# Sigmoid attention: four heads' scores in 32-row fp32r tiles, with stacks made on the chip

## What was changed

The input is split once into two fp32r halves instead of three bf16 parts, and is not sent through DRAM. A constant of zeros and ones (1 MB, loaded at the start, its k half multiplied by the signs) picks the rows: two matmuls for each half of 512 columns make one [128, 1024] stack of all four heads in PSUM, 32 rows a head, and VectorE copies it to SBUF. Scores of a head are one matmul of 32 rows. The causal area is cut into nine tiles of 512 columns a head; two heads share a PSUM slot, so each quad has 18 sigmoids of [128, 2, 512]. The stacks of the next quad go through the same three slots, between tiles 2 and 3 (q) and tiles 3 and 4 (k). One VectorE instruction masks the diagonals of all four heads. The sigmoid tiles have a ring of six, and the loops over quads are written out.

```diff
-PARTS = 3
...
+PARTS = 4
+ROWS = PARTS * DH1
+CUTS = [[(0, 0, 512)], [(0, 512, 512)], [(3, 384, 128), (1, 128, 384)], [(1, 512, 512)], [(2, 256, 256), (6, 768, 256)],
+        [(2, 512, 512)], [(3, 512, 512)], [(4, 512, 512)], [(7, 896, 128), (5, 640, 384)]]
+NT = len(CUTS)
+DIAGONALS = {0: 128, 2: 128, 4: 256, 7: 128, 8: 128}
+LOW_HALF_DONE = 4
+RING1 = 6
+BEHIND = 2
 MOVES = QUAD * QUAD
-PREPARE_AT = 12
...
+FILLS = [[(0, 0), (0, 1)], [(1, 0), (1, 1)], [(2, 0), (2, 1)], "q", [(3, 0)], [(3, 1)], "k", [(4, 0)], [(4, 1)],
+         [(5, 0), (5, 1)], [(6, 0), (6, 1)], [(7, 0), (7, 1)], [(8, 0), (8, 1)]]
+def sigmoid_slots():
+    at, before, users, free = {}, {}, {}, 0
+    fills = [(-1, "q"), (-1, "k")]
+    fills += [(s, unit) for s in range(QUADS) for what in FILLS for unit in ([what] if what in ("q", "k") else what)
+              if unit not in ("q", "k") or s < QUADS - 1]
+    for fill in fills:
+        slot = free % SLOTS
+        at[fill] = slot
+        if slot in users:
+            before[fill] = users[slot]
+        users[slot] = fill
+        free += 1
+    return at, before
+SIGMOID_SLOT_AT, SIGMOID_USED_BEFORE = sigmoid_slots()
...
-        a = [[z_t[:, (j * RING1 + n) * T:(j * RING1 + n + 1) * T] for n in range(RING1)] for j in range(QUAD)]
+        a = [z_t[:, n * 2 * T:(n + 1) * 2 * T].rearrange("p (j q) -> p j q", j=QUAD) for n in range(RING1)]
...
-        parts = [sb(f"part{n}", [P, B * T], BF16) for n in range(PARTS)]
...
+        xt_hi, xt_lo = sb("xt_hi", [P, B * T], F32R), sb("xt_lo", [P, B * T], F32R)
+        q_stack = [sb(f"q{n}", [P, T], F32R) for n in range(2)]
+        k_stack = [sb(f"k{n}", [P, T], F32R) for n in range(2)]
+        choice = sb("choice", [P, QUAD, 2, 2, P])
+        choose = sb("choose", [P, QUAD, 2, 2, P], F32R)
...
+            sp.dma_start(choice[:, :, :, :, :], choices).then_inc(small_loaded, 16)
...
-            def store(g):
...
-            def body(s, par):
...
-            def scores(s, par, at):
...
+            def slot_free(s, unit):
+                if (s, unit) not in SIGMOID_USED_BEFORE:
+                    return
+                t, user = SIGMOID_USED_BEFORE[s, unit]
+                if user in ("q", "k"):
+                    pe.wait_ge(stack_ready, (t + 1) * 2 + 1 + "qk".index(user))
+                else:
+                    pe.wait_ge(attn_ready, tile_number(t, user[0]) * 2 + user[1] + 1)
+            def stack(s, what):
+                slot_free(s - 1, what)
+                out = slots[SIGMOID_SLOT_AT[s - 1, what]]
+                b, hq, c = s // (QUADS // B), s % (QUADS // B), "qk".index(what)
+                for c0 in (0, HALF):
+                    at = slice(b * T + c0, b * T + c0 + HALF)
+                    pe.matmul(out[:, c0:c0 + HALF], choose[:, hq, c, 0, :], xt_hi[:, at], start=True, stop=False)
+                    m = pe.matmul(out[:, c0:c0 + HALF], choose[:, hq, c, 1, :], xt_lo[:, at], start=False, stop=True)
+                m.then_inc(stack_psum, 1)
+            def scores(s, units):
+                for unit in units:
+                    slot_free(s, unit)
+                t = units[0][0]
+                heads = [2 * pair + h for _, pair in units for h in range(2)]
+                col = 0
+                for i, q0, width in CUTS[t]:
+                    for j in heads:
+                        r = slice(j * ROWS, (j + 1) * ROWS)
+                        c0 = j % 2 * HALF + col
+                        m = pe.matmul(slots[SIGMOID_SLOT_AT[s, (t, j // 2)]][:, c0:c0 + width], k_stack[s % 2][r, i * P:(i + 1) * P],
+                                      q_stack[s % 2][r, q0:q0 + width], start=True, stop=True)
+                        if j % 2 and (i, q0, width) == CUTS[t][-1]:
+                            m.then_inc(scores_ready, 1)
+                    col += width
+            def weigh(s, t):
+                if t == 0:
                     pe.wait_ge(values_ready, s + 1)
-                if k == 0 and first(s):
...
+                    pe.wait_ge(acc_read[0], s)
+                if t == 1:
+                    pe.wait_ge(acc_read[1], s)
+                n = tile_number(s, t)
+                pe.wait_ge(attn_ready, 2 * n + 2)
+                if t in DIAGONALS:
+                    pe.wait_ge(masked_ready, masks_done(s, t))
+                col = 0
+                for i, q0, width in CUTS[t]:
+                    for j in range(QUAD):
+                        m = pe.matmul(acc[32 * j:32 * j + 32, q0:q0 + width], values[s % 2][:, i, j, :],
+                                      a[n % RING1][:, j, col:col + width], start=(i == 0), stop=True, skip_group_check=True)
+                    col += width
+                m.then_inc(steps_done, 1)
+            pe.wait_ge(choose_ready, 2)
+            pe.wait_ge(split_ready, GROUPS)
+            stack(0, "q")
+            stack(0, "k")
+            for s in range(QUADS):
+                pe.wait_ge(stack_ready, 2 * s + 2)
+                for what in FILLS:
+                    if what in ("q", "k"):
+                        if s < QUADS - 1:
+                            stack(s + 1, what)
+                        continue
+                    scores(s, what)
+                    t, pair = what[-1]
+                    if pair == 1 and tile_number(s, t) >= BEHIND:
+                        n = tile_number(s, t) - BEHIND
+                        weigh(n // NT, n % NT)
+            for t in range(NT - BEHIND, NT):
+                weigh(QUADS - 1, t)
...
-            def high_parts(g):
+            def split_high(g):
                 act.wait_ge(x2t_psum, g + 1)
-                nc.scalar.activation(parts[0][:, tokens(g)], bank_b[g], ACT.Copy).then_inc(high_ready, 1)
-                act.wait_ge(rest_ready, g + 1)
-                nc.scalar.activation(parts[1][:, tokens(g)], rest, ACT.Copy).then_inc(mid_ready, 1)
+                nc.scalar.activation(xt_hi[:, tokens(g)], bank_b[g], ACT.Copy).then_inc(x2t_high, 1)
...
-            def body(s):
...
+            split_high(2)
+            split_high(3)
+            def attention(s, t, pair):
+                n = tile_number(s, t)
+                act.wait_ge(scores_ready, 2 * n + pair + 1)
+                if pair == 0 and n >= RING1:
+                    act.wait_ge(steps_done, n - RING1 + 1)
+                nc.scalar.activation(a[n % RING1][:, 2 * pair:2 * pair + 2, :], slots[SIGMOID_SLOT_AT[s, (t, pair)]], ACT.Sigmoid,
+                                     scale=4.0 * DH1 ** -0.5).then_inc(attn_ready, 1)
+            for s in range(QUADS):
+                for t in range(NT):
+                    for pair in range(2):
+                        attention(s, t, pair)
...
-            def low_parts(g):
...
+            def split_low(g):
+                dve.wait_ge(x2t_high, g + 1)
+                nc.vector.tensor_tensor(xt_lo[:, tokens(g)], bank_b[g], xt_hi[:, tokens(g)].bitcast(F32),
+                                        ALU.subtract).then_inc(split_ready, 1)
...
+            for c in range(2):
+                nc.vector.tensor_scalar(choose[:, :, c, :, :], choice[:, :, c, :, :], 1.0 if c == 0 else cols[:, SS:SS + 1], None,
+                                        ALU.mult).then_inc(choose_ready, 1)
...
-            def mask(s, at):
...
+            def mask(s, t):
+                n, step = tile_number(s, t), DIAGONALS[t]
+                dve.wait_ge(attn_ready, 2 * n + 2)
+                count = 2 if len(CUTS[t]) == 2 else 1
+                diagonals = a[n % RING1][:, :, 0:count * step].rearrange("p j (c w) -> p j c w", c=count)[:, :, :, 0:P]
+                nc.vector.tensor_tensor(diagonals, diagonals,
+                                        from_key_on.unsqueeze(1).unsqueeze(1).broadcast_to([P, QUAD, count, P]),
+                                        ALU.mult).then_inc(masked_ready, 1)
+            def stacked(s, what):
+                dve.wait_ge(stack_psum, 2 * s + 1 + "qk".index(what))
+                if s >= 2:
+                    dve.wait_ge(scores_ready, tile_number(s - 2, NT - 1) * 2 + 2)
+                source = slots[SIGMOID_SLOT_AT[s - 1, what]]
+                nc.vector.tensor_copy((q_stack if what == "q" else k_stack)[s % 2][:, :], source).then_inc(stack_ready, 1)
...
-            def body(s, par):
...
+            def finish(s):
+                for n in range(MOVES):
+                    move(s, n)
+                residual3(s)
             dve.wait_ge(values_zeroed, 2)
             prepare(0, 0)
-            body(0, 0)
...
+            stacked(0, "q")
+            stacked(0, "k")
+            for s in range(QUADS):
+                last = s == QUADS - 1
+                mask(s, 0)
+                mask(s, 2)
+                if s > 0:
+                    turn(s - 1, 1)
+                if not last:
+                    stacked(s + 1, "q")
+                if last:
+                    dve.wait_ge(experts_loaded, 16 * EXPERT_LOADS)
```

(147 more changed lines are left out.)

44 lines of the change are left out of this document (8 added, 36 removed).

## What the kernel has to compute

```python
x_h = x.reshape(B, T, H, HD)                 # B 2, T 1024, H 16, HD 8
Q = x_h * jnp.sign(bv_q)
K = x_h * jnp.sign(bv_k)
V = x_h * jnp.sign(bv_v)
scores = jnp.einsum('bqhd,bkhd->bhqk', Q, K) * HD ** (-0.5)
causal = jnp.tril(jnp.ones((T, T), dtype=bool))
attn = jnp.where(causal, jax.nn.sigmoid(scores * 4.0), 0.0)
out = jnp.einsum('bhqk,bkhd->bqhd', attn, V).reshape(B, T, D)
x = _layernorm(x + out, axis=-1)
```

## The kernel as it stood

| | |
|---|---|
| Time, median of 3 runs | 685.5 us (683.78 to 685.99) |
| Profiled execution | 683.32 us, span 681.5 us |
| TensorE matmul busy | 612.0 us (90%) |
| TensorE weight load busy | 345.4 us (51%) |
| VectorE busy | 466.3 us (68%) |
| ScalarE busy | 478.8 us (70%) |
| Sigmoids of the attention, first to last start | 425.8 to 589.2 us |
| ScalarE busy from 480 to 500 us | 18.04 of 20 us |
| TensorE matmul busy from 480 to 500 us | 19.47 of 20 us |

### Its profile

How to read it: one execution, slowest core, us unless ns; L and a number is a source line. 1 busy time by engine, 2 the same in 40 slices (tenths; PEclk the granted TensorE clock), 3 DMA queues, 4 the chain that set the end, 5 groups by cost and what they waited for, 6 DMA issues and landing times. The chain is left out here.

```text
span 681.5 us, 12717 instructions
## 1 busy us (share of the span) xinstructions
PE 612.0 (90%) x4267; PEld 345.4 (51%) x4267; DVE 466.3 (68%) x1554; ACT 478.8 (70%) x885; POOL 74.9 (11%) x156
## 2 busy tenths in 40 slices
PE   5799999999999999999888953979999998869995
PEld 4466556665566665555458842212222222238884
DVE  3666776667777677777545787336675666987887
ACT  4687787777877877877652564959889888634542
POOL 0011111111111111111137003000000000000000
PEclk9899999999999999999898977979999999959998
DMA  5000000000000000000011026852345441000000
GB/s 189 1 2 1 1 0 2 1 1 1 1 1 1 1 1 1 2 1 1 1 57 33 1 83 132 132 100 44 59 60 59 63 55 21 1 0 1 1 32 31
DMA packets 13580, 20.11 MB, mean 30 GB/s; under 512 B 2632, under 2 KB 7784, under 8 KB 13400
## 3 DMA queue, kind: packets, MB, share of 16 engines
q1 hardware_dynamic: 13096, 18.85, 14.3%
q0 software_dynamic: 432, 0.59, 0.6%
HBM read 15.24 MB, written 4.19 MB: 29 GB/s over the span
## 5 line engine op out<-in xcount | busy, mean ns | idle before, releaser
L297 ACT ACTIVATE a_e<-a_e,a_min 128x1024 f32<-128x1024 f32 (+7 forms) x256 | 195.3, 765 | 38.2 <-DVE a_min L355 37.2
L355 DVE CUSTOM_DVE_ANT_0 a_e<-psum,a_masks 128x1024 f32<-128x1024 f32 (+7 forms) x256 | 179.9, 754 | 41.8 <-PE psum L208 41.7
L887 ACT ACTIVATE z_t<-psum 128x896 f32<-128x896 f32 (+4 forms) x192 | 140.6, 823 | 26.3 <-PE psum L782 25.4
L223 PE MATMUL psum<-a_e,a_vs 128*64 128x512 f32 (+3 forms) x768 | 143.6, 501 | 5.4 <-POOL a_vs L420 4.5
L1020 DVE TENSOR_TENSOR z_t<-z_t,e_consts 128x128 f32<-128x128 f32 x256 | 67.9, 287 | 60.6 <-ACT z_t L887 57.2
L782 PE MATMUL psum<-m_q,m_k 96*128 96x512 bf16 (+3 forms) x384 | 85.4, 338 | 16.5 <-DMA m_k<-k_parts 10.9
L223 PEld LDWEIGHTS psum<-a_e,a_vs 128*64 128x64 f32 x768 | 47.6, 136 | 81.6 <-issue 43.7
L420 POOL TENSOR_TENSOR a_vs<-a_v,a_rec 128x128 f32<-128x128 f32 x128 | 52.2, 408 | 299.3 <-DVE a_rec L363 209.0
L797 PE MATMUL psum<-z_t,m_v 128*32 128x512 f32 (+3 forms) x768 | 82.9, 506 | 2.0 <-DVE z_t L1020 2.0
L208 PE MATMUL psum<-a_qh,a_kh 64*128 64x384 f32 (+3 forms) x384 | 74.2, 381 | 4.2 <-DVE a_min L355 4.2
L782 PEld LDWEIGHTS psum<-m_q,m_k 96*128 96x128 bf16 x384 | 27.3, 98 | 98.7 <-ACT z_t L887 68.8
(11 more groups left out here) (155 smaller groups left out, 763.2 us busy)
## 6 DMA issues: line engine op xcount, KB each, us to landing
m_q<-q_parts SPq DMA_DIRECT2D x72, 64.0 KB
m_k<-k_parts SPq DMA_DIRECT2D x63, 64.0 KB
q_parts<-m_part SPq DMA_DIRECT2D x12, 128.0 KB, 2.3
k_parts<-m_signed SPq DMA_DIRECT2D x12, 128.0 KB, 2.1
z_t<-in_x_t SPq DMA_DIRECT2D x2, 512.0 KB, 5.0
m_work<-in_x_rows SPq DMA_DIRECT2D x1, 1024.0 KB, 4.8
z_t<-in_w SPq DMA_DIRECT2D x2, 512.0 KB
out<-z_t SPq DMA_DIRECT2D x4, 256.0 KB, 2.5
```

The costliest lines, as they stand in the source:

```text
L223: m = pe.matmul(z_acc[h * DH0:(h + 1) * DH0, c0:c1], v_scaled[i][:, h, :], e[h][i][:, c0:c1], start=(PLACE[i] == 0), stop=True, skip_group ...
L297: nc.scalar.activation(e[h][i][:, :], e[h][i][:, :], ACT.Exp, bias=row_min[:, h, i:i + 1], scale=-1.0, accum_out=row_sum[:, h, i:i + 1]).t ...
L355: nc.vector.tensor_tensor_reduce(e[h][i][:, :], scored(s, what, i, h), masks[:, T - w:T], 1.0, LARGEST, ALU.add, ALU.min, row_min[:, h, i: ...
L887: nc.scalar.activation(a[j][k % RING1][:, c0:c1], tiles[at % SLOTS][:, c0:c1], ACT.Sigmoid, scale=4.0 * DH1 ** -0.5).then_inc(attn_ready, 1)
```

## Timing with the edit

Slower: a run takes 3.1% more time than it did.

The changed kernel takes 705.73 us (median of 4 runs, 704.37 to 707.47) against 684.65 us (median of 4 runs of the kernel before): a ratio of 1.0307, 95% interval 1.0276 to 1.0339. It is 21.1 us slower. The span of the profiled execution grew from 681.5 to 704.1 us, by 22.6 us.

A forecast was written before the change was run, and what follows sets the result against it. ScalarE's sigmoids were taken to set the pace: 135 us busy, 40 us of waits and 3 us of gaps make a 178 us pass, 14 longer than 163.8, less 4 at the start: 695 us, range 683 to 708.

The forecast's parts named there:

- start of the first sigmoid: Ahead of the sigmoid attention: shorter VectorE splitting, despite 1 MB more constants, was put at a first sigmoid 4 us earlier.
- sigmoids busy: ScalarE in the pass: 144 sigmoids of 1024 elements at 0.94 us each, 135 us.
- the waits ahead of pieces 4 and 5 in seven quads: ScalarE idle about 2.9 and 2.8 us in each of seven quads, 40 us in all.
- The mechanism: Stacks share the scores' three PSUM slots; VectorE empties them in program order behind masks, so ScalarE waits, 40 us.
- 3 us of small gaps: ScalarE's idle time in the pass besides the waits ahead of pieces 4 and 5: 3 us.
- lost clock: TensorE's idle stretches could cost it granted clock; named as an upward risk, with no size.
- the larger load: The loads of the constants at the start grow by 1 MB; no time was given for it.
- the upper end of the estimate: VectorE's copy of a q or k stack out of its PSUM slot was estimated at 0.65 to 1.2 us.
- The prediction's own: Rival: VectorE clears the slots twice as fast, stalls are 20 us, removed starvation wins, 675 us; chance of faster 0.18.

## Looking back

### Why the prediction was right in direction and wrong in size

Three words first. A piece is one of the nine tiles of 512 columns of a quad, 0 to 8. The weighing of a piece is TensorE's multiplication of its sigmoids by the values. The pass runs from the first sigmoid to the last.

The main cause of the slowdown is the way the new stacks take through the scores' three PSUM slots: VectorE empties them in program order, behind masks and a transpose, and ScalarE, which sets the pace, stands still meanwhile. With nothing changed but VectorE's order (transpose, then q copy, then the mask of piece 2; k copy ahead of the mask of piece 4) the kernel took 661.9 us, 2.7% under the kernel before instead of 3.1% above it.

The prediction was 695 us, 9.5 us above the 685.5 us of before; measured were 705.7 us, 21.1 us above the 684.65 us that the kernel before took beside it. By parts, in the profiled executions:

| Part | forecast | measured |
|---|---|---|
| start of the first sigmoid | 4 us earlier | 0.3 us later (425.8 to 426.1) |
| sigmoids busy | 135 us | 136.0 us |
| the waits ahead of pieces 4 and 5 in seven quads | 40 us | 37.6 us |
| other gaps of the pass | 3 us | 16.1 us |
| behind the last sigmoid | no change | 3.6 us shorter (91.9 to 88.3) |

The span grew by 0.3 + 25.9 - 3.6 = 22.6 us, where 25.9 is the new pass (136.0 + 37.6 + 16.1 = 189.7 us) less the old 163.8.

- **The mechanism was right, and so was its price.** The prediction summed 2.9 us ahead of piece 4, behind VectorE's mask of piece 2, the transpose and the q copy, and 2.8 us ahead of piece 5, behind the mask of piece 4 and the k copy. (Its summands for piece 4 add up to 4.1 to 4.7 us ahead of the 1.9 that ScalarE covers, not to 4.8.) Most quads showed 2.24 and 3.29 us, and the first quad, which has no transpose, only 0.62 ahead of piece 4: that the total came so close is in part luck. Ahead of piece 4 a second chain, as long as the predicted one, ran beside it: the weighing of piece 1, which waits for the transpose and stands ahead of the k stack in TensorE's program. With the copies put first but not the transpose, the wait ahead of piece 5 vanished and that ahead of piece 4 grew to 3.3 us; even with all later stacks left out, 1.6 to 1.9 us remained there in each of the quads after the first (669.0 us), and with the transpose moved too it went (651.5 us).
- **The term that failed is "3 us of small gaps".** It was 16.1 us. The prediction named lost clock as an upward risk and left it out of the sum. The chip granted TensorE 0.83 of its clock from 440 to 520 us and 0.86 over the pass (0.97 over the pass before): behind the 3.4 us wait for the k copy, scores took 0.80 us instead of 0.50 and weighings 1.94 instead of 1.07, and ScalarE then waited another 0.4 to 0.8 us ahead of each of the next one or two pieces, 7.5 us in seven quads. Eight throwaway matmuls a quad inside that wait removed these gaps: 695.0 us, 7 to 11 us less with more work, and 9.0 us less idle time ahead of the sigmoids. That is the Trainium skill's page "TensorE: Matmul & The Clock Gate", section "HAM oscillation — how this bites in real kernels": a wait that comes round in every tile lets the array's clock fall, and each following tile starts cold. The trace agrees, with 0.50 granted behind that wait (513 to 519 us).
- The rest of the small gaps are three things. Ahead of piece 3, 0.54 us in each of six quads, the q stack (1.13 us) stands with a weighing (1.07) between two scores; it stays at the full clock, too. In the first quad 2.60 us come there, as a weighing of 1.94 us and the q stack run at a low clock (0.73 from 426 to 444 us). And in the last quad 1.92 us come ahead of piece 4 from the weighing that waits for the transpose, and 0.68 behind it.
- **The start was the other failed term, though its size is not certain.** The shorter splitting and the missing transfers are there: from the end of VectorE's first wait to the first sigmoid it took 61.2 us instead of 65.1, the 4 us of the forecast. But VectorE came out of that wait 4.14 us later (364.87 instead of 360.73): 3.06 us because the wait for the constants, with 1 MB more, is 9.73 instead of 6.67 us, and 1.08 us because the stage itself began later. That 1.08 us says nothing of the change: over all ten profiled executions the stage began at 353.8 to 356.3 us. In the other executions with the same load order the first sigmoid started at 423.4 to 426.0 us, 2.3 us earlier than before to 0.3 later, so the whole 4 us never came. The prediction mentioned the larger load and gave it no price. With the constant loaded last the wait was 7.6 us.
- The VectorE copies cost the upper end of the estimate, 1.19 to 1.23 us, not 0.65. The Trainium skill's page "VectorE: DVE Perf Modes", section "Why PSUM operands drop a tier", says that an operand in PSUM keeps fp32 work at its plain rate; the trace agrees, with 1.22 us for 128x1024 out of PSUM and 0.65 us for the same size between two places in SBUF.
- The rivals fall. The prediction's own was that VectorE clears the slots twice as fast, so that the waits cost 20 us: they cost 37.6. If the 32-row fp32r scores had been too slow, or the written-out loops had cost code loading, the kernel without the later stacks and with the transpose moved (651.5 us) would not have shown 136 sigmoids in 124.8 us.
- The part behind the last sigmoid says little of the change. The changed kernel and its eight variants run the same program there, and it took 88.3 to 91.6 us. It was shortest, 88.3 and 88.5 us, in the two executions that were granted the full clock from 20 to 40 us behind the last sigmoid; the kernel before, with 0.83 there, took 91.9 us, and two of the variants, with 0.83 and 0.84, took 91.6 and 91.0.

### What to carry to other kernels

When a change moves data on the chip through buffers that the pacing engine also uses, write down for each buffer who empties it and what stands ahead of that instruction in its engine's program: here the order of three lines was worth some 40 us (ratios of 1.031 and 0.973 to the kernel before). Look at waits in TensorE's own program as well: a matmul that waits for something else holds back matmuls that are ready (here the weighing that waited for a transpose held the scores behind it for 1.6 to 1.9 us a quad). And when a sum gives TensorE idle stretches that come round, price the clock that they cost from a stretch of the trace that shows it, instead of naming it as a risk.

### What the runs showed of the hardware that was not expected

Adding work made the kernel faster: 56 matmuls of 512 columns (2.1 us a quad) in a wait of TensorE took 7 to 11 us off, because the granted clock stayed at 1.00 (440 to 580 us). At the two levels of 2.4 and 1.2 GHz, matmuls of 512 columns started 0.23 and 0.43 us apart (in the matmuls that make the stacks, at 509 and at 422 us, with a granted clock of 0.50 at the second). The Trainium skill's page "TensorE: Matmul & The Clock Gate", section "Wait — 56ns, not 53.3ns?", gives 215.7 and 426.7 ns for them. The trace agrees at the lower level; at the higher one its 0.23 us is a little longer, with a weight load ahead of each matmul. A wait that a VectorE copy ended (3.41 us) was enough to lose the clock; it needs no DMA for that. Not every wait does it: with only the two copies moved, TensorE waited 2.59 us a quad for the transpose, and the granted clock stayed at 1.00 from 460 to 560 us.
